# A vision tower on one core: shared, router and routed down products in f32, six blocks kept for the last stage

## The diff under test

Shared expert, router and the routed down products now use f32 operands in one product each; the routed up products stay in f16 halves. The weights of the shared expert and of the routed down products are loaded as f32 and no longer split; the copies of the hidden values to high and low halves (`high`, `low`) is gone, and the hidden tile has three buffers. The 64 remaining rows of the 192 are held two by two, in partitions 0 to 63 and 64 to 127, and their products are taken in pairs on the two halves of the array. Transposes read the f32 rows. `NLATE` goes from 5 to 6, so 108 chunks stand beside the routing and 36 in the last stage, where the final sums go to three buffers of their own and a load no longer waits for a store.

```diff
-NLATE = 5
+NLATE = 6
-PACE = [5, 5, 4] * ((NBLK - 1) // 3) + [8]
-XR = 8
+PACE = [5, 4] * ((NBLK - 1) // 2) + [6]
+XR = 9
...
+def up_products(nc, pe, half_ps, c, gate, up, wa, wb, x, n):
+
+    def half(k, i, start):
+        rows, m = slice(64 * i, 64 * i + 64), min(n - 256 * i, 256)
+        return nc.tensor.matmul((gate, up)[k][:, 256 * i:256 * i + m], wb[rows, k], x[rows, BT:BT + m],
+                                start=start, stop=not start, skip_group_check=True)
+
+    half(0, 0, True).then_inc(half_ps, 1)
+    half(1, 1, True).then_inc(half_ps, 1)
+    for k, o in enumerate((gate, up)):
+        nc.tensor.matmul(o[:, 0:n], wa[:, k], x[:, 0:n], start=False, stop=False, skip_group_check=True)
+    pe.wait_ge(half_ps, 2 * c + 2)
+    half(0, 1, False)
+    return half(1, 0, False)
...
             def up(c):
                 b, m = divmod(c, NSH)
                 if c >= 2:
                     pe.wait_ge(s["hf_ready"], c - 1)
-                for k, (ps, done) in enumerate(((psg, "g_ps"), (psu, "u_ps"))):
-                    cols = slice(m * 128, (m + 1) * 128)
-                    prods = ((wa[0], 0), (wa[1], 0), (wa[0], 2), (wb[0], 1), (wb[1], 1))
-                    for a, (wt, x) in enumerate(prods):
-                        last = nc.tensor.matmul(ps[:, m % 2], wt[:, k, cols], xt[b % XR][:, x],
-                                                start=(a == 0), stop=(a == 4))
-                    last.then_inc(s[done], 1)
+                up_products(nc, pe, s["half_ps"], c, psg[:, m % 2], psu[:, m % 2], wa[:, m], wb[:, m], xt[b % XR], BT).then_inc(s["gu_ps"], 1)
...
-                    prods = ((hh, 0), (hh, 1), (hl, 0))
-                    for a, (hx, k) in enumerate(prods):
-
-                        last = nc.tensor.matmul(o, hx[m % 2][:, ts], wd[k][:, m],
-                                                start=(a == 0 and m == 0 and t % 2 == 0),
-                                                stop=(a == 2 and m == NSH - 1), skip_group_check=True)
+                    last = nc.tensor.matmul(o, hf[c % HF][:, t * 128:(t + 1) * 128], wd[:, m],
+                                            start=(m == 0 and t % 2 == 0), stop=(m == NSH - 1), skip_group_check=True)
...
-            def high(c):
-                act.wait_ge(s["hf_ready"], c + 1)
-                if c >= 2:
-                    act.wait_ge(s["down"], c - 1)
-                nc.scalar.copy(hh[c % 2][:], hf[c % 2][:]).then_inc(s["hh_ready"], 1)
...
-            def low(c):
-                dve.wait_ge(s["hh_ready"], c + 1)
-                nc.vector.tensor_tensor(hl[c % 2][:], hf[c % 2][:], hh[c % 2][:],
-                                        ALU.subtract).then_inc(s["hl_ready"], 1)
...
             def down(i, q):
...
-                prods = ((h0h, 0, 4 * HE), (h0h, 1, 4 * HE), (h0l, 0, 4 * HE), (h1s, 0, 4 * HE + D),
-                         (h1s, 1, 4 * HE + D))
                 for k in range(NT):
                     o = pso[:, k // 2, (k % 2) * D:(k % 2 + 1) * D]
-                    for m, (h, part, off) in enumerate(prods):
-                        last = nc.tensor.matmul(o, h[q][:, k * 128:(k + 1) * 128],
-                                                w[part][:, bass.ds(col + off, D)],
-                                                start=(m == 0 and k % 2 == 0), stop=(m == 4), skip_group_check=True)
+                    rows = slice(k * 128, (k + 1) * 128)
+                    nc.tensor.matmul(o, h0[q][:, rows], wd[:, bass.ds(col, D)], start=(k % 2 == 0), stop=False,
+                                     skip_group_check=True)
+                    last = nc.tensor.matmul(o, h1[q][0:H1, rows], wd[0:H1, bass.ds(col + D, D)], start=False, stop=True,
+                                            skip_group_check=True)
...
-            for b in range(NBLK):
-                if b >= BEHIND:
-                    store(b - BEHIND)
+            for b in range(NBLK + RING):
                 if b >= RING:
-                    sp.wait_ge(stored[(b - RING) % BEHIND], 32 * ((b - RING) // BEHIND + 1))
-                load(b)
+                    sp.wait_ge(all_added, b - RING + 1)
+                if b < NBLK:
+                    load(b)
+                if b >= RING:
+                    store(b - RING)
...
-                while done < c + 1 - FIRST_COMBINED:
+                while done < (c - 3) * 3 // 4:
```

More of the change, by code:

```diff
@@ L67 @@
 RX = XW + 8
-W_SHARED = 4 * HS + NSH * D
-W_EXPERT = 4 * HE + 2 * D
-W_COLS = W_SHARED + E * W_EXPERT
+W_CHUNK = 4 * 128 + D
+W_SHARED = NSH * W_CHUNK
+W_UP = 4 * HE
+W_DOWN = 2 * D
+W_STAGE = W_UP + W_DOWN
+HF = 3
 UNIT = BT
@@ L881, in mix @@
         return {"sync": sync, "tensor": tensor, "scalar": scalar, "vector": vector, "done": done, "read": read, "slot_free": slot_free}
-def weight_pieces():
-    cuts = [n * W_SHARED // 4 for n in range(4)] + [W_SHARED + e * W_EXPERT for e in range(E + 1)]
-    return [(lo, hi - lo) for lo, hi in zip(cuts, cuts[1:])]
 def load_weights(queue, io, weights, n):
-    at, width = weight_pieces()[n]
-    queue.dma_start(weights["stage"][n % 2][:, 0:width], io["w_all"][:, at:at + width]).then_inc(weights["in"][n % 2], 16)
+    at = W_SHARED + n * W_UP
+    queue.dma_start(weights["stage"][n % 2][:, 0:W_UP], io["w_all"][:, at:at + W_UP]).then_inc(weights["in"][n % 2], 16)
 def load_constants(nc, io, ctx):
@@ L914, in feed_forward @@
     with ExitStack() as ctx:
-        t = {"w": [ctx.enter_context(nc.sbuf_tensor(f"ffn_w_{n}", [128, W_COLS], F16)) for n in ("hi", "lo")],
+        t = {"w_shared": ctx.enter_context(nc.sbuf_tensor("ffn_w_shared", [128, W_SHARED], F32)),
+             "w": [ctx.enter_context(nc.sbuf_tensor(f"ffn_w_{n}", [128, E * W_UP], F16)) for n in ("hi", "lo")],
+             "w_down": ctx.enter_context(nc.sbuf_tensor("ffn_w_down", [128, E * W_DOWN], F32)),
              "ident": consts["ident"],
-             "units": ctx.enter_context(nc.sbuf_tensor("units", [128, 2, NU], U32)),
+             "units": ctx.enter_context(nc.sbuf_tensor("units", [128, 3, NU], U32)),
              "expert": ctx.enter_context(nc.sbuf_tensor("expert", [128, NU], F32)),
              "pairs": ctx.enter_context(nc.sbuf_tensor("pairs", [128, 1], U32)),
-             "xt": [ctx.enter_context(nc.sbuf_tensor(f"xt{i}", [128, 3, BT], F16)) for i in range(XR)],
+             "xt": [ctx.enter_context(nc.sbuf_tensor(f"xt{i}", [128, BT + BT // 2], F32)) for i in range(XR)],
              "alpha": [ctx.enter_context(nc.sbuf_tensor(f"alpha{i}", [128, NT], F32)) for i in range(XR)],
@@ L980, in shared_weights @@
 def shared_weights(t):
[L982 to L986, removed]
+    w = t["w_shared"][:].rearrange("p (m c) -> p m c", m=NSH)
+    wa, wb = (w[:, :, i * 256:(i + 1) * 256].rearrange("p m (k h) -> p m k h", k=2) for i in range(2))
+    return wa, wb, w[:, :, 4 * 128:W_CHUNK]
+def up_products(nc, pe, half_ps, c, gate, up, wa, wb, x, n):
[10 more added lines that the diff above has]
+    return half(1, 0, False)
 def patch_tiles(b):
@@ L1095, in shared_expert @@
         hin = [sb(f"hin{i}", [128, NT, D]) for i in range(2)]
+        xn = sb("xn", [128, NT, D])
         sg = [sb(f"sg{i}", [128, BT]) for i in range(2)]
-        hf = [sb(f"hf{i}", [128, BT]) for i in range(2)]
-        hh = [sb(f"hh{i}", [128, BT], F16) for i in range(2)]
-        hl = [sb(f"hl{i}", [128, BT], F16) for i in range(2)]
+        hf = [sb(f"hf{i}", [128, BT]) for i in range(HF)]
+        ident = sb("ident_f", [128, 128])
         psg = ctx.enter_context(nc.psum_tensor("psg", [128, 2, 512], F32))
@@ L1104, in shared_expert @@
         pso = ctx.enter_context(nc.psum_tensor("pso", [128, 2, 512], F32))
-        px16 = [psx[:, i].bitcast(F16) for i in range(2)]
         names = ("class_in", "oh_ready", "rank_ps", "slots_ready", "last_block",
-                 "carried", "table", "fill_ready", "fillers", "near", "stage_hi", "stage_lo", "wrf_hi", "wr_ready", "memsets",
+                 "carried", "table", "fill_ready", "fillers", "near", "stage_hi", "stage_lo", "w_in0", "w_in1", "w_in2", "ident_ready", "rest_ps", "memsets",
                  "rows_in0", "rows_in1", "h2_ready", "stats_ready", "mv_ready", "nm_ready", "ve_ready", "rs_ready", "nb_ready", "xn_ready",
@@ L1111, in shared_expert @@
         s = {name: sem("b_" + name) for name in names}
-        s.update((name, sems[name]) for name in ("g_ps", "u_ps", "sg_ready", "hf_ready", "hh_ready", "hl_ready", "down",
+        s.update((name, sems[name]) for name in ("gu_ps", "sg_ready", "hf_ready", "half_ps", "down", "w_down_in",
                                                  "units_ready", "ranks_read", "out_ready", *(f"sent{i}" for i in range(NR))))
@@ L1148, in sync @@
             sp.dma_start(t["class"][:], cls[0:1].to_broadcast([128, D])).then_inc(s["class_in"], 16)
-            stage_in(2)
-            stage_in(3)
+            for i, (first, last) in enumerate(((0, 1), (1, 2), (2, NSH))):
+                cols = slice(first * W_CHUNK, last * W_CHUNK)
```

(112 more changed lines are left out.)

149 lines of the change are left out of this document (57 added, 92 removed).

## What the kernel has to compute

```python
xf = jnp.fft.rfft2(xp, norm='ortho').real * freq_weight_h[:, None] * freq_weight_w[None, :]
h = concatenate([cls, xf.reshape(B, N, -1) @ proj_w.T + proj_b], axis=1) + position_embeddings
h = h + ifft(fft(u_dl, n=nfft) * Kf)[..., :seq_len].real      # u is layernorm(h)
x = _layernorm(h)
probs = softmax(x @ router_w)
gates, idx = top_k(probs, 2)
gates = gates / sum(gates)
g = silu(einsum('bsd,edh->bseh', x, w_gate))                   # E=8, D=192, H=192
u = einsum('bsd,edh->bseh', x, w_up)
expert_out = einsum('bseh,ehd->bsed', g * u, w_down)
routed = einsum('bse,bsed->bsd', dense_g, expert_out)
shared = silu(x @ ws_gate) * (x @ ws_up) @ ws_down             # hidden 768
alpha = sigmoid(x @ sg_w + sg_b)
h = h + alpha * shared + (1.0 - alpha) * routed
```

## The kernel as it stood

| stretch, us | what runs | TensorE busy | GpSimd busy | VectorE busy | DMA share | GB/s |
|---|---|---|---|---|---|---|
| 350 to 450 | routing and shared chunks | 95.96 of 100 | 77.97 | 83.12 | 0.33 | 103 |
| 550 to 650 | the same | 97.17 of 100 | 76.87 | 81.98 | 0.24 | 73 |
| 800 to 850 | routed units | 49.40 of 50 | 38.10 | 40.85 | 0.69 | 155 |
| 1000 to 1050 | last stage | 47.33 of 50 | 23.01 | 31.80 | 0.67 | 227 |
| 1050 to 1090 | last stage | 33.19 of 40 | 20.64 | 31.67 | 0.94 | 310 |
| 1090 to 1119 | end | 12.75 of 29 | 11.06 | 16.51 | 0.63 | 208 |

### Its profile

The page is one execution under the profiler, slowest core; times in us unless marked ns, Lnnn a source line. Parts: engine busy times, 40 slices in busy tenths (PEclk is TensorE's granted clock), DMA queues, the critical chain, the costliest instruction groups (busy, mean ns, idle before and its releaser), DMA issues.

```text
span 1118.7 us, 24220 instructions
## 1 busy us (share of the span) xinstructions
PE 1022.1 (91%) x7867; PEld 716.6 (64%) x7868; DVE 868.0 (78%) x2631; ACT 557.3 (50%) x1047; POOL 632.1 (57%) x637
## 2 busy tenths in 40 slices
PE   5998999597699998999999999899999999989884
PEld 4988889497466665666666666455666666655552
DVE  6999867667688788888787877678887888766785
ACT  1244543266565565556555564255656556543221
POOL 0135422000578778677777786247777777773553
PEclk9999999699799999899999999899999999989997
DMA  9698886947313323232122224656767766616996
GB/s 330 204 319 277 264 271 177 227 123 195 92 63 101 101 87 115 84 115 83 62 75 81 75 94 169 164 116 136 165 147 155 147 155 159 148 66 204 326 308 210
DMA packets 192771, 178.63 MB, mean 160 GB/s; under 512 B 127050, under 2 KB 156942, under 8 KB 192650
## 3 DMA queue, kind: packets, MB, share of 16 engines
q1 hardware_dynamic: 158402, 127.47, 41.7%
q0 software_dynamic: 19488, 39.17, 10.2%
q10 hardware_dynamic: 14760, 10.46, 2.9%
HBM read 90.78 MB, written 66.93 MB: 141 GB/s over the span
## 4 chain that ended last, share of the span: by engine, by line
PE 44%; POOL 20%; issue 15%; DVE 13%; DMA 4%; ACT 1%; SPq 1%; POOLq 0%; DVEq 0%; ACTq 0%
POOL routed L1387 13%; PE u_out L1756 7%; PE ps L514 6%; PE u_gate L1740 5%; PE u_short L1740 5%; PE u_up L1740 5%; PE conv L825 3%; DMA end_part<-parts 3%; POOL rs L1363 2%; PE psg L1221 2%; DVE sums L653 2%; PE pso L1236 2%; PE conv L829 2%; PE psu L1221 2%; DVE u L538 2%
## 5 line engine op out<-in xcount | busy, mean ns | idle before, releaser
L1816 POOL DMA_INDIRECT parts<-unit_yu,unit_token x208 | 204.3, 982 | 91.0 <-issue 49.3
L1387 POOL DMA_INDIRECT routed<-rows_w,slot x198 | 214.7, 1085 | 64.3 <-issue 64.0
L514 PE MATMUL ps<-w,sums 128*98 128x192 f32 x768 | 146.2, 335 | 2.1 <-DVE sums L653 2.1
L1568 DVE SCALAR_TENSOR_TENSOR hf<-psu,sg 128x512 f32<-128x512 f32 x120 | 82.8, 690 | 71.9 <-PE psu L1221 46.4
L1308 ACT ACTIVATE sg<-psg 128x512 f32<-128x512 f32 x120 | 71.8, 599 | 128.6 <-PE psg L1221 128.5
L1236 PE MATMUL pso<-ffn_w_hi,hh 128*128 128x192 f16 x480 | 119.1, 248 | 14.6 <-DVE hl L1573 9.7
L514 PEld LDWEIGHTS ps<-w,sums 128*98 128x98 f32 x768 | 120.6, 169 | 9.9 <-DVE sums L653 2.4
L445 POOL TENSOR_TENSOR e_rs<-e_ve,mhalf 98x8 f32<-98x8 f32 x16 | 51.9, 3243 | 126.5 <-DVE e_ve L690 120.5
L1236 PE MATMUL pso<-ffn_w_hi,hl 128*128 128x192 f16 x480 | 119.0, 248 | 0.0
L1236 PE MATMUL pso<-ffn_w_lo,hh 128*128 128x192 f16 x480 | 119.0, 248 | 0.0
L1221 PE MATMUL psg<-xt,ffn_w_hi 128*128 128x512 f16 x360 | 118.9, 385 | 0.0
(11 more groups left out here) (237 smaller groups left out, 2747.6 us busy)
## 6 DMA issues: line engine op xcount, KB each, us to landing
sums<-in_xa_dram SPq DMA_DIRECT2D x48, 392.0 KB, 6.2
sums<-in_xb_dram SPq DMA_DIRECT2D x48, 392.0 KB, 7.1
end_part<-parts SPq DMA_DIRECT2D x48, 384.0 KB, 5.1
resid<-sums ACTq DMA_DIRECT2D x32, 294.0 KB
hin<-resid SPq DMA_DIRECT2D x48, 192.0 KB, 3.7
out_dram<-end_part SPq DMA_DIRECT2D x48, 192.0 KB, 3.7
stage<-in_w_all_dram SPq DMA_DIRECT2D x8, 576.0 KB, 4.7
routed<-stage SPq DMA_DIRECT2D x11, 392.0 KB, 5.5
```

What stands on the lines that cost most here:

```text
L514: nc.tensor.matmul(out, xa[(C * g + c) % NSLOT][:, t], w32[:, c], start=(plain and c == 0 and k == 0), stop=False, skip_group_check=True)
L1387: nc.gpsimd.indirect_dma_start(out=routed[:, :], out_offset=bass.IndirectOffsetOnAxis(ap=slot[q][:, k, t:t + 1], axis=0), in_=rows_w[q][:, ...
L1568: nc.vector.scalar_tensor_tensor(out=hf[i][:], in0=psu[:, i], scalar=1.0 / SCALE, in1=sg[i][:], op0=ALU.mult, op1=ALU.mult).then_inc(s["hf ...
L1816: nc.gpsimd.indirect_dma_start(out=parts[:, :], out_offset=bass.IndirectOffsetOnAxis(ap=token[r][:, k:k + 1], axis=0), in_=y[r][:, k, :], ...
```

## Measured

The kernel now needs 32.5% more time.

The changed kernel takes 1477.55 us (median of 10 runs, 1471.48 to 1483.87) against 1115.68 us for the kernel before (10 runs): a ratio of 1.3247, 95% interval 1.3219 to 1.3275. The forecast was 1065 us, faster. The profiled execution has a span of 1482.1 us.

A forecast was written before the change was run, and what follows sets the result against it. The prediction took GpSimd as the only limit beside the routing and DMA as the last stage's; savings of 26 (beside routing) + 2 (start) + 11 (routed) + 12 (last stage) = 51 us gave about 1065 us, range 1040 to 1092.

The forecast's parts named there:

- The step that failed: TensorE's product price: f32 taken at twice f16, from 0.175 us against 0.08 us at 192 columns.
- 2.0 to 2.5 us for a shared chunk: Shared expert on TensorE: down products about 0.7 us, full up products 0.86, half ones 0.43 to 0.9; 3.15 us before.
- a saving of 11 us in the stage: Routed stage: 0.24 us less a unit on TensorE, GpSimd's four scatters needing about 4.8 us of 5.06; 52 units.
- The named way to the other side: If 512-column f32 products cost four times f16, a chunk exceeds 4 us, TensorE binds every stage, about 1190 us; slower 0.04.
- 26 and 12 us: Savings: about 26 us beside the routing over 25 blocks; about 12 us in the last stage, chiefly at its slow start.
- both floors: Beside the routing, GpSimd at about 15.6 us a block; in the last stage, about 93 us of DMA work.

## Review

### Why the prediction was wrong

**Main cause.** An f32 product costs TensorE 4.0 to 4.4 times what an f16 product of the same columns costs (0.33 to 0.35 us against 0.081 at 192 columns, 0.96 against 0.216 at 512), and the change puts one f32 product in place of only three f16 ones; in the up products a full and a half one stand in place of five. TensorE was near its limit in most of the kernel before (96 to 97 us of 100 beside the routing) and bounds the changed one nearly wholly (busy 1431.3 us of 1482.1). With nothing changed but the operands of the shared and router products to f16 (with the copies that make them), one product each, their low halves left out, the same program took 1143.9 us instead of 1477.6.

**The step that failed.** The prediction took f32 at twice f16, from "six f32 products of 192 columns in 1.05 us". They were three products. Each f32 product stands in the trace as two records (lines), and 0.175 us is the price of a record: a product costs 0.35 us against 0.08 us in f16. The profile before showed it to anyone who counted:

```profile
L514 PE MATMUL ps<-w,sums 128*98 128x192 f32 x768 | 146.2, 335 | 2.1 <-DVE sums L653 2.1
...
L1236 PE MATMUL pso<-ffn_w_hi,hh 128*128 128x192 f16 x480 | 119.1, 248 | 14.6 <-DVE hl L1573 9.7
```

The f32 group has 768 records, and the source's loops give 16 groups of images x 4 x 2 x 3 = 384 products. The f16 group has 480 records for 120 chunks of four products (a chunk is one hidden slice of 128 of the shared expert, for one block of 512 tokens). The Trainium skill, in "FP8 and Floating Point Precision", section TensorE Precision Notes, says that true f32 makes four passes through the array, one for each product of high and low parts. This case's trace agrees: two records, each at 0.163 to 0.175 us, are worth about four f16 products at 0.08 us.

**The sum with the right price.** The prediction had 2.0 to 2.5 us for a shared chunk instead of 3.15; it took 4.57. In each chunk down products went from 0.99 to 1.39 us and up products from 2.16 to 3.18 us; for each block the transposes went from 0.67 to 1.58 us and the router's products from about 0.5 to 1.5 us, where an f32 record takes 0.08 to 0.13 us however few its columns. Beside the routing: before 120 x 3.15 + 25 x 1.2 = 408 us, after 114 x 4.57 + 25 x 3.1 = 598 us, so +190 us; measured +199.3. The last stage does 36 chunks for 30, and 36 x 4.57 = 165 us fill most of its 171.4 us (+50.0). Not all of a chunk is the price of its records: the products over 64 rows and 256 columns, in two pairs, took 1.27 us, where four steps at half the 0.48 us of 512 columns would be 0.96. That is some 0.3 us a chunk, an estimate of 45 us over 150 chunks. It may be the effect of the next paragraph, since a chunk too changes between 64 and 128 rows; no run tried it.

**The routed stage.** For each unit (512 rows of one expert) the prediction had eight f32 products at 1.4 us in all instead of twenty f16 ones at 1.62, and so a saving of 11 us in the stage; the stage took 114.1 us more. The eight products took about 4.1 us. At 0.35 us each it would be 2.8 us. The rest is a second effect, which no line of the diff names: products over 128 and over 64 rows came in turn, and at each change the next weight load was no longer hidden behind the product before it: its row shows a gap of 0.23 us. With the eight products sorted by their rows and nothing else changed, the kernel took 1411.8 us, 66 us less.

**The named way to the other side.** The prediction did put a price on "f32 costs four times f16", with 1190 us, and gave slower 0.04. The mechanism was the right one, but 1190 us does not follow even from its own price: over 4 us a chunk instead of 3.15 is, over the 150 chunks, at least 127 us more, so over 1240 us. The measured 4.57 us makes 213 us of the chunks alone, and the transposes, the router, the routed products and the changes between row counts, for which it had no term, come on top.

**What held.** Pairs of 64-row products on the two halves of the array run at once (they start 10 ns apart). With cheap shared products the stage beside the routing is indeed bound by GpSimd and the last one by its transfers (DMA share 0.90): with the shared and router operands in f16 they took 65 us and 27 us less than in the kernel before. The forecast had 26 and 12 us for them, so it set both floors too high: GpSimd's scatters, for one, took 1006 ns instead of 1090. Separate buffers for the final sums do start loads sooner: alone, on the kernel before, they gave 6.5 us (1109.2 for 1115.7 us) where 12 were forecast for that stage. None of these floors mattered for the time, because the price on the one engine that was nearly full was wrong.

**What one f32 step costs by itself.** With the shared down products alone in f32, on the kernel before, the time was 1131.3 us, 15.6 us more: 0.31 us more a chunk on TensorE, of which some 20 us came back beside the routing. The copies to halves and the waits for them are what went away there; TensorE's busy share rose from 97% to 100%.

Not tried by a run of their own are the up products, the transposes and the router in f32; their shares stand on the timelines alone. Nor was the sixth late block, which leaves the number of chunks at 150.

### What to carry to other kernels

Before a row's mean becomes a price, divide its count by the number of operations in the source: a product that leaves two records costs twice its row. Here three f16 products on split halves beat one f32 product, as TensorE was the limit (1115.7 against 1131.3 us for the shared down products alone). That f32 would pay where TensorE has room and the engines that make the halves have none is not shown by any run here. Sort products by the rows of the array that they use, and change between 64 and 128 rows as seldom as possible.

### What the runs showed of the hardware

- A product in f32 leaves two matmul and two weight-load records. Steps between records: 0.163 to 0.175 us at 192 columns, 0.48 us at 512, and 0.12 to 0.13 us at both 9 and 128 columns. There the columns do not set the step; with 64 columns of weights instead of 128 it was 0.075 us (eight records in 0.60 us), which points to the f32 weight load (186 to 197 ns in its row, against 98 in f16). In f16: 0.081 us at 192, 0.216 us at 512, 0.025 us at 9.
- A change between products over 64 and over 128 rows cost about 0.2 us: with two changes a unit instead of eight, over 52 units, the kernel took 66 us less. The Trainium skill's "TensorE: Matmul & The Clock Gate", section The mechanism, says that a weight load is pulled ahead of running matmuls when it goes to other rows of the array or to the background weight buffer. The runs agree in part: loads were hidden between products over the same 64 rows and between those over the same 128, but at a change, in either direction, the gap of 0.22 to 0.23 us stood ahead of the load.
- GpSimd's indirect DMAs and its subtractions were faster where the split of the hidden values was gone (350 to 600 us): the scatter's row fell from 1090 ns to 1041 with the shared down products alone in f32, and to 1006 with the shared and router operands in f16; the larger subtraction fell from 1383 to 1240 and 1167 ns. VectorE's busy share does not explain it by itself: it was 72% in that f16 variant and 44% in the changed kernel, and the scatters took 1006 and 1011 ns. The cause stays open.
